# Multiplying by the z gate after the loop over heads instead of inside it, in a Macaron layer with a Mamba2 mixer

**Trace summary.** How to read it: one execution, slowest core, us unless ns; L and a number is a source line. 1 busy time by engine, 2 the same in 40 slices (tenths; PEclk the granted TensorE clock), 3 DMA queues, 4 the chain that set the end, 5 groups by cost and what they waited for, 6 DMA issues and landing times.

```text
span 9019.8 us, 106803 instructions; the slowest of 8 cores (8854.1 to 9019.8 us)
## 1 busy us (share of the span) xinstructions
PE 5315.2 (59%) x22944; PEld 2309.6 (26%) x22944; DVE 4377.8 (49%) x11279; ACT 1888.0 (21%) x3892; POOL 60.0 (1%) x117
## 2 busy tenths in 40 slices
PE   0068888544445345345444444363478989889888
PEld 0023333222122122122222222121233333333333
DVE  2046566455554554654554554536531322456564
ACT  0023334211211212112112112111112121323241
POOL 1000000000000000000000000000000000000000
PEclk7589999755656557556556556565587897897988
DMA  9953443200101002002001001020034343343433
GB/s 179 211 155 114 126 125 113 79 1 13 53 1 38 28 1 65 1 1 64 1 13 53 1 24 42 1 65 1 1 101 122 118 138 117 106 137 110 136 117 124
DMA packets 191429, 652.91 MB, mean 72 GB/s; under 512 B 21472, under 2 KB 46176, under 8 KB 179552
## 3 DMA queue, kind: packets, MB, share of 16 engines
q1 hardware_dynamic: 174672, 590.41, 21.0%
q0 software_dynamic: 16176, 55.66, 4.0%
HBM read 629.56 MB, written 72.09 MB: 78 GB/s over the span
## 4 chain that ended last, share of the span: by engine, by line
PE 43%; DVE 32%; issue 12%; DMA 7%; ACT 3%; DVEq 2%; ACTq 0%; SPq 0%; POOL 0%; POOLq 0%
PE ps L252 42%; DVE arena L588 4%; DVE arena L583 4%; DVE arena L784 4%; DVE hstate L1050 3%; DVE arena L592 3%; DVE arena L938 2%; DVEq L92 2%; DVE arena L1032 2%; DMA arena<-wffn 2%; DVE arena L1121 2%; DVE arena L1038 1%; DMA arena<-wm 1%; DVE arena L994 1%; DVE arena L779 1%
## 5 line engine op out<-in xcount | busy, mean ns | idle before, releaser
L252 PE MATMUL ps<-arena,wk 128*128 128x512 f16 x15552 | 3745.6, 403 | 1017.6 <-DMA wk<-cffn 486.1
L252 PEld LDWEIGHTS ps<-arena,wk 128*128 128x128 f16 x15552 | 1560.9, 102 | 3194.1 <-issue 2020.7
L252 PE MATMUL ps<-arena 128*64 128x128 f16 (+1 forms) x1568 | 475.6, 303 | 1544.6 <-DVE arena L938 1482.6
L1066 ACT ACTIVATE arena<-arena 128x128 f32<-128x128 f32 x1024 | 316.6, 309 | 2496.5 <-DVE arena L994 2496.5
L583 DVE SCALAR_TENSOR_TENSOR arena<-arena,prm,ps 128x512 f32<-128x512 f32 x512 | 382.1, 746 | 621.2 <-ACT arena L581 532.4
L252 PEld LDWEIGHTS ps<-arena 128*64 128x64 f16 (+1 forms) x1568 | 198.3, 126 | 1786.3 <-issue 1722.5
L994 DVE TENSOR_SCALAR arena<-ps,arena 128x128 f32<-128x128 f32 x1024 | 358.9, 350 | 293.7 <-PE ps L252 221.7
L1003 DVE TENSOR_TENSOR arena<-arena,ps 64x128 f16<-64x128 f16 x1024 | 286.3, 280 | 388.4 <-PE ps L252 296.0
L578 ACT ACTIVATE arena<-ps,prm 128x512 f32<-128x512 f32 x512 | 351.8, 687 | 525.9 <-DVE arena L588 515.8
L588 DVE SCALAR_TENSOR_TENSOR arena<-arena,prm 128x512 f32<-128x512 f32 x512 | 384.1, 750 | 53.6 <-DVE arena L583 0.5
L1050 DVE SCALAR_TENSOR_TENSOR hstate<-hstate,arena,ps 64x64 f16<-64x64 f16 x1024 | 278.4, 272 | 183.8 <-DVE arena L1038 126.1
(11 more groups left out here) (123 smaller groups left out, 3859.4 us busy)
## 6 DMA issues: line engine op xcount, KB each, us to landing
wk<-cffn SPq DMA_DIRECT2D x512, 512.0 KB, 4.0
wk<-cm SPq DMA_DIRECT2D x256, 512.0 KB, 3.9
wk<-cip SPq DMA_DIRECT2D x136, 512.0 KB, 3.8
wk<-cop SPq DMA_DIRECT2D x64, 512.0 KB, 3.8
arena<-wffn POOLq DMA_DIRECT2D x16, 1024.0 KB, 14.4
cffn<-arena SPq DMA_DIRECT2D x16, 1024.0 KB, 8.9
arena<-wm POOLq DMA_DIRECT2D x16, 1024.0 KB, 11.8
cm<-arena SPq DMA_DIRECT2D x16, 1024.0 KB, 7.1
```

The source lines that it names most:

```text
L252: e.matmul(a, l, r, start=st, stop=sp, tile_position=tp),
L1066: sD[s] = B.E("s", lambda e, s=s: e.activation(Dex[s % 2], e1[s % 2], AF.Exp), waits=[(s_v, ve1[s])], inc=s_s)
```

**Timings so far.**

| what | value |
|---|---|
| time, median of 3 runs | 9031.87 us (9021.52 to 9153.66) |
| the profiled execution: time, span | 9021.52 us, 9019.8 us |
| spans of its cores | 8854.1 to 9019.8 us |
| TensorE busy | 5315.2 us (59%) |
| VectorE busy | 4377.8 us (49%) |
| ScalarE busy | 1888.0 us (21%) |
| chain that ended last, by engine | PE 43%, DVE 32%, issue 12%, DMA 7%, ACT 3% |
| TensorE's granted clock, 3030 to 3120 us (a loop over heads) | 0.50 |
| DMA share, 0 to 225 and 225 to 520 us | 0.93, 0.93 |

**Computes.**

```python
_, ys = jax.lax.scan(step, h0, (xsT, dtT, BT, CT))   # h = h*dA + dt*x B ; y = h C
y = jnp.moveaxis(ys, 0, 1) + xs * D[None, None, :, None]
y = y.reshape(Bt, L, D_INNER)
y = y * jax.nn.silu(z)                               # the gate
y = y * jax.lax.rsqrt(jnp.mean(jnp.square(y), axis=-1, keepdims=True) + EPS) * norm_w
return y @ out_proj_w.T
```

**Change tried.** It has two parts. The loads of x tiles 1 to 7 are no longer issued between the casts of `ffn1`'s weights, but between those of the next matrix. And the 16 gate multiplications of a chunk leave the loop over heads and stand behind it, one after another, ahead of the squares; ScalarE's square of block c still waits for gate c (`vgate[c]`).

```diff
         cache_ready[key] = ((y_wb[0], y_wb[0].n), (y_wb[1], y_wb[1].n))
-        emit_xtile()
+        if key != "ffn1":
+            emit_xtile()
...
-                vgate = {}
                 tslot = {}
...
                             vevac[2 * p2] = vevac[2 * p2 + 1] = vv
                             guard(ybk2, s_v, vv)
-                            vgate[p2] = B.E("v", lambda e, p2=p2, q=q: e.tensor_tensor(
-                                yq[:, p2 * 128:(p2 + 1) * 128],
-                                yq[:, p2 * 128:(p2 + 1) * 128],
-                                zsilu[:, p2 * TT + q * 128:p2 * TT + q * 128 + 128],
-                                ALU.mult), waits=[(s_v, vv)], inc=s_v)
-                            B.dr("v")
...
                 B.dr("v")
+                vgate = {}
+                for c in range(NC16):
+                    vgate[c] = B.E("v", lambda e, c=c, q=q: e.tensor_tensor(
+                        yq[:, c * 128:(c + 1) * 128], yq[:, c * 128:(c + 1) * 128],
+                        zsilu[:, c * TT + q * 128:c * TT + q * 128 + 128], ALU.mult),
+                        waits=([(s_v, vevac[30]), (s_v, vevac[31])] if c == 0 else []),
+                        inc=s_v)
+                    B.dr("v")
```

**Forecast.** The prediction took a serial ring of VectorE and TensorE to bound the loop over heads. From 9032 us it took 278 off for the gates and added 51 behind the loop: 8805 us, range 8745 to 8885.

**Effect.** Run time went down by 3.9%.

The kernel after takes 8793.65 us (median of 13 runs, 8632.12 to 9117.92), beside 9058.9 us for 14 runs of the kernel before (8993.48 to 9243.89). The ratio of after to before is 0.9613, with a 95% interval from 0.9469 to 0.9757. The change makes the kernel faster; from 9031.87 us the ratio gives 8682 us.

A forecast was written before the change was run, and what follows sets the result against it.

The forecast's parts named there:

- VectorE and TensorE run the loop as a serial ring, and the gate stands in it: Loop over heads: after y's matmuls VectorE alone runs eviction, gate, updates and decay product; TensorE sits idle 2.81 us.
- 0.58 us a pair, 278 us in all: Loop over heads: without the gate, 0.91 less the eviction's 0.33 comes off each of 480 pairs, saving 278 us.
- 51 us come back behind the loop, as the squares start later: Behind the loop: squares wait for gates and end about 1.6 us later in each of 32 chunks, costing 51 us.
- The order of the x tiles changes nothing: First FFN: its first weights are read at 513.67 us behind all casts on one queue, so no gain is priced.
- the start of the sum: The whole kernel's time before the change, taken as 9032 us, from which 278 was subtracted and 51 added.
- The two terms: 278 us off in the loop over heads and 51 us back behind it, over 32 chunks.
- The strongest counter-case: Gates exposed in full behind the loop cost 169 us, a 0.3 us update wait leaves 134 off: 9067 us; no own chance.

**Why the prediction was right in its mechanism and wrong in its range.**

**The cause.** The kernel is faster because VectorE's 16 gate multiplications a chunk no longer stand between the eviction of y and the product that TensorE waits for. With that move alone the kernel took 8630.7 us on undisturbed dies (those that kept the higher clock, median of their cores), beside 8861.3 before and 8621.7 with the whole change; its loop over heads took 81.26 us a chunk, as in the whole change, beside 91.26.

**"VectorE and TensorE run the loop as a serial ring, and the gate stands in it": right.** TensorE's idle time ahead of each pair's matmul for y fell from 2.81 to 2.15 us, by as much as the distance between evictions (5.57 to 4.91 us). The gate's 0.66 us a pair come apart in two runs. With only the wait behind it taken out, a pair takes 5.27 us; with the gate besides moved half a pair later, to where VectorE waits for TensorE, it takes 5.02 us, and the kernel 8592.4 us on undisturbed dies. So 0.30 us were the wait, 0.25 the place in the serial stretch, and 0.11 are left even in the slot. The gates' busy time, 0.22 us each, was not the price.

**"0.58 us a pair, 278 us in all": too small.** The loop gave back 10.00 us a chunk, 0.67 for each of 15 pairs, 320 us in all. The term took the 0.91 us from eviction to state update and left the eviction its full 0.33 us before the update could start. With no wait for VectorE's own result between them, the update starts 0.26 us after the eviction does, while the eviction still runs. Nearly half of the price was such a wait: with only the wait behind the gate taken out, the update followed the gate after 0.18 us instead of 0.47, and the kernel took 8729.8 us on undisturbed dies, 131.5 less than before. The Trainium skill, on the page "VectorE: DVE Perf Modes", section "The DRAIN you can't avoid", says of eight chained tensor copies that a semaphore after each costs nothing extra over one after the last. This case's runs do not agree for the gate and the update: the wait cost 0.30 us a pair. The page's next section, "Two Vector instructions with no wait between them", says that a held instruction starts only when every earlier VectorE instruction has finished, and the first section adds that one that is not held starts earlier; the update that starts while the eviction still runs behaves as one that is not held.

**"51 us come back behind the loop, as the squares start later": too small.** It was 2.19 us a chunk, 70 us. The first square started 1.64 us after the last eviction, where 1.4 was forecast, since VectorE needed 0.31 us from its last state update to the first gate and ScalarE 0.37 from the start of that gate. And the second pair of squares started 1.14 us after the first, not 0.81, as it waited for the sums of the first pair, which only started at the end of the squares. That the gates run under the squares was right: 16 of them took 5.17 us, and only these 2.19 showed.

**"The order of the x tiles changes nothing": right.** With that part alone undisturbed dies took 8860.0 and 8864.0 us, beside 8861.3 before. The first FFN waits for the last cast on the queue that brings its weights, at 540 us in that run and 514 to 517 in the two traces of before and after, and the same bytes have to move until then.

**The step that failed: the start of the sum.** The forecast was 9032 - 278 + 51 = 8805 us, with a range of 8745 to 8885. The two terms gave 227 us, and the chunks show 250 (320 less 70), undisturbed dies 239.6; either difference, 23 or 13 us, would have been held by the range. The 9032 us were not the kernel's own time: the slowest cores of the profiled execution had a mean granted clock of 0.70, while cores of the same execution at 0.72 took 8854 to 8883 us, and the list of cores said so. Undisturbed dies of the kernel before take 8861.3 us, 171 less than the 9032 of the sum. From 8861.3, 227 us less is 8634, 13 us above the 8621.7 that was measured. The 8682 us that the ratio of 0.9613 gives lie only 60 us above the undisturbed dies of the kernel after, where the 9032 lay 171 above those of the kernel before. So of the 123 us between 8805 and 8682 some 110 are this unequal share of lower clocks, and 13 the terms. Which clock a run got was luck: the shortest of 14 runs of the kernel before took 8993.48 us, the shortest of 13 of the kernel after 8632.12, near its undisturbed dies. It was luck as well that the range of 8745 to 8885, laid around this base, holds the median of all runs after, 8793.65 us. What pulled the clock of a die down in one run and not in another stays open. The strongest counter-case, in which all gates show behind the loop and the update still waits, failed at both of its steps: the gates did not show in full, and the update did not wait.

**What to carry to other kernels.**

In a loop that two engines run as a ring, price an instruction by the stretch it stands in and not by its busy time: 0.22 us of work cost 0.66 us a pair in the serial stretch with a wait behind it, 0.36 there without the wait, and 0.11 in a slot where its engine waited anyway. Count the waits of an engine for its own results in that stretch first; here one, behind which nothing read the result, could be taken out for 131.5 us. And before a difference is added to a time, look at the clock of each core: here a base with a die at 0.70 moved the forecast by 171 us, while its terms were off by 23.

**What the runs showed of the hardware.**

The length of a gap on VectorE goes with the number of waits that stand behind one another in it, counted from the wait for its own last result on. The traces show 0.10 to 0.11 us with one wait (eviction to gate, and between the gates behind the loop), 0.17 to 0.18 with two (between the two groups of scalings, and from them to the gate in the slot), 0.24 with three (gate to state update, and update to decay product) and 0.31 with four (last update to first gate behind the loop), with hardly any spread over the 32 to 512 places of each. That is some 0.07 us for each further wait. It is read from these rows and the kernels' source; no run changed the number of waits by itself and kept the first. With no wait for its own result, one instruction starts before the last has ended: 0.26 us after the start of an eviction of 0.33, and 0.18 us after that of a gate of 0.23.

The loop over heads runs at a granted clock of 0.50, the 1.2 GHz level, in either kernel, on cores 0, 1, 6 and 7, which are in it for most of the time looked at (3034 to 3124 us before, 3034 to 3059 us after). TensorE was busy for 37.77 of 90 us of it before (core 0), and for 9.80 of 25 us after (core 1); the shorter idle times did not lift the clock there.
